# Two unit widths in the first mixture, router products per turned tile, short rank products, and twelve row buffers in the edge loops

### Which function is being tuned?

```python
# L0 graph layer, twice (8 heads of 96, then 1 head of 768), over 20,000 edges
e = leaky_relu(fs[src] + fd[dst], 0.2)
logits = einsum('ehd,hd->eh', e, attn)
alpha = segment_softmax(logits, dst)
out = segment_sum(alpha[:, :, None] * fs[src], dst, num_segments=N)

# L0 mixture: 8 experts, 768 -> 3072 -> 768, top 2 of 8
probs = softmax(x @ router_w + router_b)
top_p, top_i = top_k(probs, 2); top_p = top_p / sum(top_p)
for e in range(8):
    h = gelu(x @ w1[e] + b1[e]); y = h @ w2[e] + b2[e]
    out = out + combine[..., e:e+1] * y

# L2 mixture: 6 experts, 768 -> 96 -> 768, top 2; L3 mixture: 8 experts, 768 -> 768, top 2
```

### What does the change do?

- The first mixture knows two widths, 192 and 256 columns, with one test; a unit of at most 128 filled columns now takes 192.
- The rounded copy of the hidden activations is made by ScalarE after its Gelu; VectorE made it before.
- The router's products of a tile are issued after the next tile has been turned (the last tile's at the end). The loads of the second and third router's weights are issued earlier.
- The ranks take three matmuls over all tiles at once; VectorE adds up the choices of the tiles above beforehand. The plan of the units is made right after the choices, and its count of empty slots later.
- The edge loops have EU = 12 row buffers, and the second scatters ten groups back; the first still scatters six back. The target numbers come in chunks of CH = 8 groups, and their two buffers lie in another tile.

```diff
-EU = 8
-CH = 16
+EU = 12
+CH = 8
@@ buffers
-        spread_ids = [WB[:, (EU + 1) * GW + 2 * P + 1024 * b:(EU + 1) * GW + 2 * P + 1024 * (b + 1)].bitcast(F16)
-                      for b in range(2)]
+        spread_ids = [PTz[:, CH * P // 2 * b:CH * P // 2 * (b + 1)].bitcast(F16) for b in range(2)]
@@ SyncE: loads
             sp.wait_ge(s_sec, 2)
+            router(1)
             params(2)
...
-            router(1)
...
             sp.wait_ge(s_sec, 6)
+            router(2)
...
-            router(2)
@@ GpSimd: edge loops
-            LAG = 6
+            AHEAD = (6, EU - 2)
...
-                for i in range(ES + LAG):
+                ahead = AHEAD[g]
+                for i in range(ES + ahead):
                     if i < ES:
                         gathers(i)
...
-                    if i >= LAG:
-                        scatter(i - LAG, g)
+                    if i >= ahead:
+                        scatter(i - ahead, g)
@@ TensorE: turning and routing
-            def transpose_rows(n, src):
+            def transpose_rows(n, src, then=None):
...
                         tr.then_inc(s_trp, 1)
+                    if then and t:
+                        then(t - 1)
+                if then:
+                    then(T - 1)
...
-            transpose_rows(2, XN)
-            route(0, 2)
+            transpose_rows(2, XN, lambda t: route(0, 2, t))
@@ TensorE: ranks
-                for t in range(T):
-                    for b in range(t + 1):
-                        pe.matmul(PS[0:R, 5, t * 8:(t + 1) * 8], before[:] if b == t else ones[0:R, 0:R],
-                                  pick[:, 2, b, :], start=(b == 0), stop=(b == t))
-                for t in range(T):
-                    mm = pe.matmul(PS[:, 6, 0:8], ones[0:R, :], pick[:, 2, t, :], start=(t == 0), stop=(t == T - 1))
-                mm.then_inc(s_rank, 1)
+                pe.matmul(PS[0:R, 5, 0:8 * T], before[:], pick[:, 2].rearrange("p t e -> p (t e)"),
+                          start=True, stop=False)
+                pe.matmul(PS[0:R, 5, 0:8 * T], ones[0:R, 0:R], above[:, 0:T].rearrange("p t e -> p (t e)"),
+                          start=False, stop=True)
+                pe.matmul(PS[:, 6, 0:8], ones[0:R, :], above[:, T], start=True, stop=True).then_inc(s_rank, 1)
@@ TensorE: a unit of the first mixture
                     with pe.If(eighths > 1):
-                        with pe.If(eighths > 3):
-                            groups(u, TU // 2)
-                        with pe.Else():
-                            groups(u, 3 * TU // 4)
+                        groups(u, 3 * TU // 4)
                     with pe.Else():
                         groups(u, TU)
@@ ScalarE: hidden
                 def hidden(u, g):
+                    wait(act, s_ub, u * NG + g - 1)
                     for c in range(FC):
...
                         act.activation(part, part, ACT.Gelu).then_inc(s_ug, 1)
+                        act.wait_ge(s_ug, n + 1)
+                        large = hid2[:, g % 2, c, 0:384].rearrange("p (b n) -> p b n", b=2)[:, :, 0:P]
+                        act.copy(large, part.rearrange("p (b n) -> p b n", b=2)).then_inc(s_hh, 1)
@@ VectorE: edge loops, router, hidden
-                    wait(dve, s_sc[i % 2], 16 * (i // 2 - 3))
+                    wait(dve, s_sc[i % 2], 16 * ((i - EU) // 2 + 1))
...
-                    wait(dve, s_alt[u % 2], 16 * (i // 2 - 3))
+                    wait(dve, s_alt[i % 2], 16 * ((i - EU) // 2 + 1))
...
                 if n == 0:
                     picks()
+                    make_plan()
...
-                dve.tensor_tensor(pick[:, 2], pick[:, 0], pick[:, 1], ALU.add).then_inc(s_pick, 1)
+                link(dve.tensor_tensor(pick[:, 2], pick[:, 0], pick[:, 1], ALU.add))
+                for t in range(T):
+                    ins = dve.tensor_tensor(above[:, t + 1], above[:, t], pick[:, 2, t], ALU.add)
+                    if t < T - 1:
+                        link(ins)
+                ins.then_inc(s_pick, 1)
...
                 def split_hidden(u, g):
-                    wait(dve, s_ub, u * NG + g - 1)
                     for c in range(FC):
...
-                        dve.wait_ge(s_ug, n + 1)
...
-                        dve.tensor_copy(large, rows_in).then_inc(s_hh, 1)
                         dve.wait_ge(s_hh, n + 1)
```

More of the change, by code:

```diff
@@ L209, in build @@
         place_of = sb("place_of", [R, T, 8])
+        above = sb("tiles_above", [R, T + 1, 8])
         slotf = sb("slotf", [R, 2, T])
@@ L684, in edges @@
                     pool.wait_ge(s_sorted, 1)
-                for i in range(ES + LAG):
+                ahead = AHEAD[g]
+                for i in range(ES + ahead):
                     if i < ES:
                         gathers(i)
-                    if g == 0 and i == LAG:
+                    if g == 0 and i == ahead:
                         pool.wait_ge(s_zeroed, LOGITS0)
-                    if i >= LAG:
-                        scatter(i - LAG, g)
+                    if i >= ahead:
+                        scatter(i - ahead, g)
             pool.memset(NEG[:], 0.0).then_inc(s_zero, 1)
@@ L914, in attend, with route @@
                 sum_up(units - 1)
-            def route(n, m):
+            def route(n, m, t):
                 e = N_EXP[n]
                 pe.wait_ge(s_rw, 48 * (n + 1))
-                for t in range(T):
[L921 to L925, removed]
+                pe.wait_ge(s_trc, 2 * T * m + 2 * t + 2)
+                for k in range(KD):
+                    mm = pe.matmul(PS[0:R, 4, t * 8:t * 8 + e], XT[:, k, t * R:(t + 1) * R], rw[:, k, 0:e],
+                                   start=(k == 0), stop=(k == KD - 1))
+                if t == T - 1:
+                    mm.then_inc(s_rtp, 1)
             def mix_bias(n):
@@ L1161, in _ @@
             attend(4)
-            transpose_rows(7, XN)
-            route(1, 7)
+            transpose_rows(7, XN, lambda t: route(1, 7, t))
             mix_bias(1)
@@ L1172, in _ @@
             attend(6)
-            transpose_rows(10, XN)
-            route(2, 10)
+            transpose_rows(10, XN, lambda t: route(2, 10, t))
             mix_bias(2)
@@ L1336, in hidden @@
                 def hidden(u, g):
+                    wait(act, s_ub, u * NG + g - 1)
                     for c in range(FC):
+                        n = (u * NG + g) * FC + c
                         part = hid[:, g % 2, c * TU:(c + 1) * TU]
-                        act.wait_ge(s_ha, u * (NG * FC) + g * FC + c + 1)
+                        act.wait_ge(s_ha, n + 1)
                         act.activation(part, part, ACT.Gelu).then_inc(s_ug, 1)
+                        act.wait_ge(s_ug, n + 1)
+                        large = hid2[:, g % 2, c, 0:384].rearrange("p (b n) -> p b n", b=2)[:, :, 0:P]
+                        act.copy(large, part.rearrange("p (b n) -> p b n", b=2)).then_inc(s_hh, 1)
                 def output_part(u):
@@ L1983, in make_plan @@
                 units, start, end = plan[:, 0, :], plan[:, 1, :], plan[:, 2, :]
-                left, last = plan[:, 3, :], plan[:, 4, :]
+                last = plan[:, 4, :]
                 link(dve.tensor_scalar(units, PS[:, 6, 0:8], 0.5, None, ALU.is_gt))
@@ L2012, in make_plan, with plan_empty @@
                 dve.tensor_copy(nunits[:], plan[:, 2, 7:8]).then_inc(s_plan, 1)
+            def plan_empty():
+                units, end, left, last = plan[:, 0, :], plan[:, 2, :], plan[:, 3, :], plan[:, 4, :]
                 link(dve.tensor_scalar(last, last, ROUND, None, ALU.add))
@@ L2023, in make_plan @@
                     link(dve.tensor_tensor(emptyf[:], emptyf[:], scratch, ALU.add))
-            def plan_empty():
                 dve.memset(PS[:, 0:2, :], 0.0)
@@ L2248, in _ @@
             dve.memset(ones[:], 1.0)
+            dve.memset(above[:, 0], 0.0)
             dve.wait_ge(s_idx, 48)
@@ L2276, in _ @@
             route(0)
-            make_plan()
             mix_bias(0)
```

### Where does the old version spend its time?

One profiled execution on the slowest core, in us unless ns is written; L12 is line 12 of the kernel. 1 busy time (PEld: TensorE's weight loads), 2 busy tenths in 40 slices (PEclk: granted clock), 3 DMA queues, 4 the chain that ended last, 5 costly groups with the idle time before them and its releaser, 6 DMA issues.

```text
span 3492.0 us, 38430 instructions
## 1 busy us (share of the span) xinstructions
PE 2742.8 (79%) x11874; PEld 1957.1 (56%) x11874; DVE 2169.2 (62%) x5194; ACT 1354.6 (39%) x2276; POOL 722.3 (21%) x756
## 2 busy tenths in 40 slices
PE   6877777687756665668899999968884888887998
PEld 3422222274322322457899999945743454656998
DVE  7788888893444343569877867856746234665332
ACT  5855555460222222136655656614512010533110
POOL 2066666400566665110000000020000000000000
PEclk9899999898887777769999999978896989996999
DMA  9745554432455554057765646640001011001220
GB/s 305 251 130 142 139 144 137 131 87 99 132 142 143 139 144 101 14 184 259 244 213 195 229 164 235 219 163 1 14 1 43 0 42 68 1 14 45 92 81 22
DMA packets 95207, 428.64 MB, mean 123 GB/s; under 512 B 27061, under 2 KB 27317, under 8 KB 89812
## 3 DMA queue, kind: packets, MB, share of 16 engines
q1 hardware_dynamic: 49690, 263.43, 22.7%
q0 software_dynamic: 45296, 162.38, 16.5%
HBM read 375.28 MB, written 50.44 MB: 122 GB/s over the span
## 4 chain that ended last, share of the span: by engine, by line
PE 57%; DVE 16%; issue 11%; ACT 5%; POOL 5%; DMA 4%; another core or an unknown queue 1%; SPq 0%; ACTq 0%; POOLq 0%; DVEq 0%
PE PS L849 10%; PE PS L1094 7%; PE PS L991 6%; PE PS L896 5%; PE PS L799 4%; PE PS L993 3%; PE PS L796 3%; PE PS L817 2%; POOL WB L663 2%; DVE W L1769 2%; POOL logits L676 2%; PE PS L882 1%; PE PS L1012 1%; DVE w1s L2043 1%; PE PS L1014 1%
## 5 line engine op out<-in xcount | busy, mean ns | idle before, releaser
L817 PE MATMUL PS<-O,WB 125*128 x644 | 310.4, 633 | 170.7 <-DVE WB L1660 92.6
L991 PE MATMUL PS<-urowsT,w1s 128*128 128x384 f32 (+2 forms) x1164 | 366.0, 378 | 56.1 <-issue 27.9
L849 PE MATMUL PS<-WB,XT 128*125 128x384 f32 (+1 forms) x1120 | 383.5, 504 | 23.0 <-DMA WB<-in_L_gnn_Wos 12.3
L676 POOL DMA_INDIRECT logits<-lgr,key x322 | 318.7, 990 | 276.9 <-DVE lgr L1688 113.1
L663 POOL DMA_INDIRECT WB<-src_rows,idx x322 | 312.1, 969 | 308.7 <-DVE idf L1601 113.7
L817 PEld LDWEIGHTS PS<-O,WB 125*128 125x128 f32 x644 | 144.2, 241 | 336.5 <-issue 307.3
L1721 DVE SCALAR_TENSOR_TENSOR WB<-PS,WB 128x776 f32<-128x776 f32 x161 | 155.5, 966 | 279.6 <-PE PS L817 114.7
L849 PEld LDWEIGHTS PS<-WB,XT 128*125 128x125 f32 x1120 | 212.3, 191 | 187.0 <-issue 34.1
L896 PE MATMUL PS<-F,PT 125*125 125x96 f32 (+3 forms) x1500 | 293.7, 349 | 18.2 <-ACT PT L1285 8.2
L993 PE MATMUL PS<-urowsT,w1s 128*128 128x192 f32 (+2 forms) x1164 | 303.1, 260 | 0.0
L1251 ACT COPY PS<-WB 128x776 f32<-128x776 f32 x161 | 130.3, 810 | 443.3 <-DMA WB<-src_rows,idx 221.1
(11 more groups left out here) (342 smaller groups left out, 5289.5 us busy)
## 6 DMA issues: line engine op xcount, KB each, us to landing
XN<-in_L_ffn_w SPq DMA_DIRECT2D x98, 769.0 KB, 4.3
PB<-in_L_ffn_w SPq DMA_DIRECT2D x97, 768.0 KB, 5.5
logits<-NEG SPq DMA_DIRECT2D x8, 1367.2 KB
WB<-logits SPq DMA_DIRECT2D x5, 2187.5 KB
WB<-targets SPq DMA_DIRECT2D x20, 512.0 KB
slot_rows<-NEG POOLq DMA_DIRECT2D x13, 768.0 KB, 59.1
slot_outs<-NEG POOLq DMA_DIRECT2D x12, 768.0 KB, 91.5
C<-in_L_ffn_expert_w SPq DMA_DIRECT2D x8, 1152.0 KB, 5.5
```

The source lines that it names most:

```text
L676: pool.indirect_dma_start(out=table, out_offset=bass.IndirectOffsetOnAxis(ap=key[:, i:i + 1], axis=0), in_=lgr[:, i % EU, 0:HEADS[g]["h"]] ...
L817: mm = pe.matmul(zw[i % 4][:, half, :], ohT[i % 2], O[0:R, bass.ds(c, 1), half * (GW // 2):(half + 1) * (GW // 2)] .rearrange("p o n -> p ...
L849: mm = pe.matmul(PS[0:R, 4 + g % 4, 0:hw], XT[:, k, t * R:(t + 1) * R], w[:, k, half * hw:(half + 1) * hw], start=(k == 0), stop=(k == kc ...
L991: pe.matmul(both(q % 2, columns), w1s[:, g % 2, 0, w:w + P], urowsT2[:, :, k * TU:k * TU + columns], start=k == 0, stop=False)
```

### How long did it take before?

| | before |
|---|---|
| time, median of 3 | 3499.02 us (3497.23 to 3500.82) |
| the profiled execution | 3493.84 us, span 3492.0 us |
| TensorE (PE) busy | 2742.8 us, 79% |
| VectorE (DVE) busy | 2169.2 us, 62% |
| ScalarE (ACT) busy | 1354.6 us, 39% |
| GpSimd (POOL) busy | 722.3 us, 21% |
| granted TensorE clock, mean | 0.881 |

### Did it help?

New time over old: 1.003, so close to no change.

The changed kernel takes 3507.19 us (median of 29 runs, 3494.96 to 3516.41), the kernel before 3496.83 us in the same comparison (29 runs): ratio 1.003, 95% interval 1.0022 to 1.0038. The change makes the kernel slower by 10 us. The profiled execution of the changed kernel has a span of 3511.5 us against 3492.0; these two executions differ by more than the medians do.

A forecast was written before the change was run, and what follows sets the result against it. Four parts, each with a limit of its own, were summed one by one: -22 - 10 - 8 - 7 + 24 - 3 = -26 us, about 3473 us, expected between 3442 and 3500.

The forecast's parts named there:

- The copy on ScalarE: First mixture: the copy leaving VectorE does not limit the wide units, where TensorE is busy; with the single branch -3 us.
- The single test: First mixture: one branch on the width in place of two, counted with the moved copy at -3 us together.
- The narrow units at 192 columns: First mixture: two units of 128 columns (80.3 us) become wide (92.9 and 91.1 us), +24 us.
- The second edge loop: GpSimd sets its pace; ten groups in flight remove most of its 50.4 us idle for logits, less than half taken: -22 us.
- The routers: First: four fifths of the products hide between tiles, -10 us; second: no wait for its late load, -7; third: nothing.
- Ranks and plan: Before the first mixture: 3 products and five small additions replace 40 rank instructions, -6 us; plan issued earlier, about -2.
- The way to be slower that I named: VectorE's waits hold edge loop, routers uncover next wait, moved copy delays rounding 2 us in eight units: about 3510 us; slower 0.08.

### Why was the prediction wrong?

The forecast was 26 us faster, 3473 us; the kernel became 10 us slower, 1.003 times the time before (interval 1.0022 to 1.0038).

**The main cause.** Two parts of the change cost more than the rest gives. With the rounded copy of the hidden activations put back on VectorE alone, the kernel took 0.9973 of the time before, 20 us less than the whole change. With the second and third router's products put back behind all five turned tiles alone, it took 0.9995, 12 us less. With both put back it took 3474.41 us, 0.9926 (0.9911 to 0.9942). So the remaining parts gain about 25 us, and these two take some 35 us. Of the 25, the traces put 12 us ahead of the first mixture and 10 us into it. That 3474 us lies beside the forecast 3473 is luck: the largest term of the forecast, 22 us in the second edge loop, is not in it.

**The copy on ScalarE: forecast -3 us together with the single test, and the step that failed most.** The step read from the windows that TensorE is the busy engine in the wide units and that the copy on VectorE does not limit them. The order of work on ScalarE was not looked at. Each copy stands between Gelu and ScalarE's rounding of the weights, and VectorE's subtraction and then the next group's sum wait for that rounding. With the copy on ScalarE this chain takes 6.95 us a group, with it on VectorE 6.02 us; both are seen in units of 128 columns, where TensorE is not the limit. TensorE's own work in a group of 192 columns takes 6.91 us. So the chain had 0.9 us a group to spare, in which it caught up after each change of unit, and has nothing left. TensorE's idle gaps in the first mixture, at 1545 to 2265 us, sum to 23.5 us with the copy on ScalarE and 15.3 with it on VectorE, and over the last seven units the clock was at its lower level for 27 us against 10. The units of 192 columns behind the first take 87.7 to 92.3 us in place of 85.7 to 86.4, and the first mixture 759.9 us in place of 738.7.

**The single test: in the same -3 us, wrong by far in the other direction.** With the copy on VectorE both before and after, the four units of 192 columns went from 91.1 to 95.4 us down to 85.7 to 86.4 us, 28 us in all, while the two of 256 columns grew by 3 us. No run had the second test alone on top of that kernel. With the test and the width of 128 put back into the changed kernel, it was 10 us slower than the changed kernel (1.006 against 1.003), its units of 192 columns were 1.5 to 4.5 us longer, and in the six units that are wide in both TensorE paused 28 us for nothing the profile shows, against 18. The Trainium skill, in "Advanced Engine Details and Errata", section Control Flow Timing, gives a compare-and-branch about 108 ns. By this case's traces TensorE pauses 2.8 to 4.8 us in a unit whose code stands behind that of another width, so the Trainium skill's figure does not cover it. In a unit whose code stands first the pause at that place is 3.1 us at most, and 0.4 to 0.5 us in most of them in the changed kernel. What TensorE waits for there, no run shows.

**The narrow units at 192 columns: forecast +24 us, right in number and partly by luck.** The units that were narrow went from 81.3 and 80.3 us to 92.9 and 90.9, +22 us, in the changed kernel. With the copy on VectorE they take 90.7 and 86.0, so leaving the width out costs 15 us; the other 7 are the moved copy.

**The second edge loop: forecast -22 us, measured -2.** The step held that GpSimd's waits for logits end with more groups in flight. Over the same stretch they were 61.5 us before and 66.6 after, and first to last scatter went from 478.1 to 476.5 us; with the lookahead back at six it was 477.9 us and the total 1.0028. The step mistook an effect for a cause: in the trace before, VectorE waits up to 8.0 us for TensorE's result although TensorE's matmuls ended up to 5.8 us earlier, and GpSimd then runs out of groups. Without the scatters this wait fell from 170.8 to 5.7 us and the copies from 2.96 to 1.59 us a group. VectorE's own waits (110.7 us), for which I took off a little more than half, took the whole gain.

**The routers: forecast -10, -7 and 0 us; measured -5, +6 and +4.** The first gave 5.2 us (8.9 less the 3.7 that the kernel was ahead already), not 10. I had taken 8 us between tiles, but in the trace before they come 8.9, 8.0, 5.6 and 1.1 us apart, so two tiles' products are left at the end, and TensorE is busy with the tile before when the last one comes. At the second I had read a wait for the load of the router's weights that was none: the chain of waits passed through that load, but TensorE stood still for nothing but the first normalised tile there (busy 11.34 of 11.40 us). The early load had nothing to give, and taking turns between turning and products met a granted clock of 0.55 in place of 0.87 and lost 6 us. At the third I had put nothing, on the ground that the five tiles are turned back to back; the granted clock was 0.50 in place of 0.65. In four executions that take turns the stretches were 17.2 to 17.3 and 18.2 to 18.3 us, in three that do not 10.7 to 11.0 and 14.6 to 15.4.

**Ranks and plan: forecast -8 us, measured -4.** From the router's last product to the slots of the tokens it took 16.9 us before and 10.5 after, but to the mixture's first product 53.5 and 49.9. The scattering of the rows and their load took 2 us longer, which is not explained. Another 0.8 us passed after VectorE's count of empty slots, which the change had moved behind the bias mix and which now ends as the rows land.

**The way to be slower that I named** came about in large part: the edge loop gained almost nothing, and the moved copy delayed the rounding of the weights, priced at 16 us and measured at 20. Its total, 3510 us, does not follow from its terms. With nothing from the loop and the two routers, -8 + 24 - 3 + 16 gives about 3528 us. That 3510 lies near the measured 3507 is luck, since the single test gained what I had not counted.

**The rest.** The 9.6 us between the second and the third router in the profiled pair lie in code that is nearly the same and at a lower clock (0.87 against 0.90 over about 240 us). The other traces show most of them to be the spread of single executions. This stretch took 365.1 us before and 374.7 in the changed kernel; in the kernels with one or two parts put back it took 374.7 us with the lookahead of six, 371.3 with the second test and the width of 128, 367.9 with the routers' products last, 368.1 with the copy on VectorE and 367.8 with these last two together. All six are at least 2.7 us above the one trace of the kernel before; whether that belongs to the change, and to which step, is not shown.

### What carries over to other kernels?

Before work is moved to a less busy engine, follow the chain through that engine's own order: what stands behind the moved instruction, and who waits for it. An engine that is busy 60% of the time is not free if the work that it feeds to others comes behind the moved piece. Change one thing at a time where parts are independent; here a gain of 25 us was hidden under two small parts that cost 35. A load in the chain of waits is worth nothing unless an engine stood still for it: look at the engine's gaps first. And compare waits over the same stretch. When a consumer waits long after its producer ended, a deeper queue in front of both was no cure here, and a run without the traffic beside them showed what it costs.

### What did the runs show of the hardware?

- Late completions. In the edge loop that gathers rows and scatters single values, VectorE waited up to 8.0 us and started up to 5.8 us after the end that the profile gives for the last matmul. All 644 matmuls are in the trace, but their ends are modelled, so it isn't told whether the matmul or its signal was late. Without the scatters this wait went from 170.8 to 5.7 us, and the core's DMA traffic rose from 140 to 272 GB/s.
- A second nested test on TensorE, whose paths are twelve groups of matmuls long, goes with units of 192 columns that are 5 to 9 us longer (91.1 to 95.4 us against 85.7 to 86.4; the other parts of the change lie between these two). Put back alone, with its narrow width, it cost 1.5 to 4.5 us a unit. A pause of 3.4 to 4.6 us near the head of each wide unit comes with it.
- The same 90 matmuls, without a gap in either order, ran 11 us with all transposes first and 17.3 us with transposes and products in turn. The granted clock was 0.87 to 0.89 and 0.55, that is, mostly the upper (2.4 GHz) and mostly the lower level (1.2 GHz), after the same attention layer and the same idle time of 3.4 us. TensorE was as busy in one as in the other. At the third router it was 14.6 to 15.4 us (0.61 to 0.65) against 18.3 us (0.50). Why the order matters to the clock, no run shows.
